# Removing and moving waits between the gathers of a graph kernel's edge loop

## The chip, the cores and the metric

The kernel runs on one core of a Trainium2 chip. The metric is the time of one execution on the device in microseconds (us). TensorE is PE in the profile, VectorE DVE, ScalarE ACT, GpSimd POOL and SyncE SP.

## The reference

Two graph layers over 6250 nodes with 64 features and 206250 edges. The part that this change touches is the second one, over the edges (`src`, `dst` are sorted by `dst`):

```python
out = jnp.concatenate([x[row], edge_attr], axis=1)
out = jax.nn.selu(out @ W1a + b1a) @ W1b + b1b
summed = jax.ops.segment_sum(out, col, num_segments=x.shape[0])
```

with `row` the source and `col` the destination of an edge, 64 features in and out. The mean over a node's edges then goes through a second small network and a layer norm.

## The kernel before, in words

The edges are cut into 202 groups of 1024 (128 partitions times 8). The first 65 groups are sorted by source earlier in the kernel (that is the POOL scatter at L994), and the last 137 groups (`NEGC`) take the way that matters here. The source half of `x[row] @ W1a` was computed per node into a table in HBM (`source_terms`), and each of the 137 groups gathers its 1024 rows of it by index.

The edge loop runs in 137 slots, h = 0 to 136, and each engine has its part of a slot written out in its own order:

- POOL issues the gathers: eight indirect DMAs per group (L1046), 128 rows of 256 bytes each, into one of six buffers. Group g is gathered two slots ahead: `gather_next` waits until `window_sums(g - 3)` is done (`seg_ready` at g - 2), until the buffer is free (`z_made`) and until the indices are there (`idx_made`).
- PE turns the edge features (`turn_attr`, L1696), multiplies them (`attr_product`, L1704, which sets `z_ready`), and sums a group's messages into a window of destinations (`window_sums`, L1712, the last but a small piece of a slot, which sets `seg_ready`).
- ACT moves what PE turned (L1287) and computes the two halves of selu (L1294, L1296).
- DVE adds the gathered rows to the product (`add_terms`, L2273), makes the one-hot window (L2279), the message (L2286) and adds PE's window sums to the accumulator (L2293).

Between these lies the work on the 169 *units* of sorted edges. Each of 173 unit steps belongs to a slot, spread evenly over slots 4 to 110: 66 slots have two steps, 41 have one, in the repeated pattern two, two, one, two, one. Slots 111 to 136 have none (there the final node stage runs beside the groups). A step on PE is `unit_sums` (L1753), `spread_lanes` (L1729) and `unit_product` (L1739 and L1743, which set `unit_z`). ACT then makes the unit's selu (L1315, L1317), and DVE makes lanes (L2309, L2311, L2312) and the unit's message (L2319). In a slot, PE's order is: first step, `attr_product(h + 1)`, `turn_attr(h + 2)`, second step if there is one, `window_sums(h)`.

All engines meet by semaphores alone. PE raises one with the last matmul of each such group. POOL's gathers carry waits of their own between the eight DMAs (`AT_START` is 3, so after the third and after the sixth): `SLOT_STEPS[g - 2]` names the unit steps of the slot in which group g is gathered, and the waits are for the `unit_product` of these steps.

Of the kernel before, what the change touches and what calls it, by code (L numbers as in the profile page):

```python
# [100 lines left out]
def splits_of(m):  # L101
    return m + 1 if m < POOL_SPLITS else POOL_SPLITS + 3 * (m - POOL_SPLITS + 1)
# [23 lines left out]
UNITS = NTILES // UT  # L126
# [4 lines left out]
AT_START = 3  # L131
# [63 lines left out]
def build(nc, x, src, dst, edge_attr, Wl1, bl1, Wr1, Wl2, bl2, Wr2, Wout, bout,  # L195
# [17 lines left out]
    with ExitStack() as ctx:  # L213
# [300 lines left out]
        unit_z, UNIT_Z = h_split, splits_of(NSB - 1)  # L514
# [338 lines left out]
        def _(pool):  # L853
# [181 lines left out]

            def gather(g, k, width=EJ, steps=()):
                for j in range(width):
                    if g == 1 and j == 2 * AT_START:
                        pool.wait_ge(attr_turned, 1)
                    if g == 2 and j == AT_START:  # L1040
                        pool.wait_ge(z_ready, 1)
                    if len(steps) >= 1 and j == AT_START and 2 <= steps[0] < UNITS + 2:
                        pool.wait_ge(unit_z, UNIT_Z + steps[0] - 1)
                    if len(steps) == 2 and j == 2 * AT_START and 2 <= steps[1] < UNITS + 2:
                        pool.wait_ge(unit_z, UNIT_Z + steps[1] - 1)
                    pool.indirect_dma_start(  # L1046
                        out=gath[k][:, j * F:(j + 1) * F], out_offset=None, in_=p_d,
                        in_offset=bass.IndirectOffsetOnAxis(ap=src_cur[k][:, j:j + 1], axis=0)).then_inc(gath_in[k], 16)

            def gather_next(g, k, width=EJ, steps=()):  # L1050
                pool.wait_ge(z_made, g - DEEP + 1)
                pool.wait_ge(idx_made, g + 1)
                pool.wait_ge(seg_ready, g - 2)
                pool.sem_inc(pool_at, 1)
                gather(g, k, width, steps)
# [3 lines left out]
                pool.memset(msg_p[i][:, :, F:F + 1], 1.0).then_inc(unit_set, 1)  # L1059
            for k in range(DEEP):  # L1060
                pool.wait_ge(idx_made, k + 1)
                if k >= 3:
                    pool.wait_ge(seg_ready, k - 2)
                gather(k, k)
            for g in range(DEEP, NEGC):
                gather_next(g, g % DEEP, edges_of(g), SLOT_STEPS[g - 2])
# [1404 lines left out]
```

## Time and profile before

| | |
|---|---|
| time, median of 3 runs | 3019.26 us (3009.71 to 3029.93) |
| the profiled execution | 3009.71 us, span 3007.9 us |
| PE busy | 2271.1 us (76%) |
| DVE busy | 1635.8 us (54%) |
| ACT busy | 1027.1 us (34%) |
| POOL busy | 1808.8 us (60%) |
| mean granted TensorE clock | 0.854 |
| edge loop | from 1301 us to 2994 us of the span |

The busy time of PE is the sum of its matmul records, whose ends are modelled, and in this loop an engine that is idle is often waiting for a semaphore from another. So what one reads is the time at which an instruction could begin, the idle time before it, and what other engines did in that time.

### The profile page before, as it was taken

The numbers are of one execution on the slowest core, as the hardware profiler recorded it, in microseconds if no ns is written. First come the engines' busy times: TensorE is split into PE (matmuls) and PEld (weight loads), VectorE is DVE, ScalarE is ACT, GpSimd is POOL, SyncE is SP. The second block draws the span as 40 slices with busy tenths as digits, with TensorE's granted clock in tenths as the row PEclk, the third lists the DMA queues.
The fourth block names the chain that finished last, engine by engine and source line by source line (L and its number), as shares of the span: only waits on it lengthen the run. The fifth ranks groups of instructions, "written<-read, shape, count | busy, mean of one in ns | idle before, by whom it ended". The sixth has DMA issues, their size and how long they took to land. (4 is left out here: it accounts for less than half of the span.)

```text
span 3007.9 us, 54310 instructions
## 1 busy us (share of the span) xinstructions
PE 2271.1 (76%) x19234; PEld 1639.2 (54%) x19234; DVE 1635.8 (54%) x3324; ACT 1027.1 (34%) x2325; POOL 1808.8 (60%) x1854
## 2 busy tenths in 40 slices
PE   2998989987798887935778777777777777765653
PEld 1554555543454444534666666666666666655643
DVE  6897989962444434443555555555555555542432
ACT  3776767640000000032333333333333333322222
POOL 5436656754566566656666565666666566666664
PEclk9999999987899989957887888889888888885655
DMA  7475879625477655424333233233333323322111
GB/s 258 168 234 157 249 227 252 179 66 130 161 210 213 210 169 168 128 64 114 62 62 61 59 62 60 60 62 62 61 60 61 61 59 61 62 53 47 44 41 40
DMA packets 524467, 342.65 MB, mean 114 GB/s; under 512 B 398996, under 2 KB 476495, under 8 KB 520781
## 3 DMA queue, kind: packets, MB, share of 16 engines
q1 hardware_dynamic: 413715, 268.37, 32.3%
q0 software_dynamic: 54240, 57.31, 8.5%
q10 hardware_dynamic: 56250, 13.52, 2.3%
q8 instruction: 160, 2.62, 0.4%
q14 instruction: 102, 0.84, 0.1%
HBM read 201.55 MB, written 137.36 MB: 113 GB/s over the span
## 5 line engine op out<-in xcount | busy, mean ns | idle before, releaser
L1046 POOL DMA_INDIRECT A_sb<-source_terms,src_cur x1092 | 1041.3, 954 | 647.4 <-issue 289.3
L994 POOL DMA_INDIRECT sorted_edges<-pm_row,pm_to x520 | 561.6, 1080 | 319.7 <-issue 145.1
L1936 DVE TENSOR_TENSOR arena<-iota_code,arena 128x2048 f16<-128x2048 f16 (+1 forms) x392 | 436.5, 1179 | 53.6 <-PE cnt_ps L1481 49.1
L1140 ACT ACTIVATE A_sb<-cnt_ps 128x392 f32 (+1 forms) x784 | 385.0, 498 | 175.7 <-PE cnt_ps L1481 109.3
L1610 PE MATMUL agg_ps<-A_sb,arena 128*128 128x448 f16 x1911 | 405.1, 366 | 47.7 <-issue 47.1
L1481 PEld LDWEIGHTS cnt_ps<-arena 128*128 128x128 f16 x3136 | 197.6, 102 | 251.7 <-issue 191.3
L1481 PE MATMUL cnt_ps<-arena 128*128 128x98 f16 x3136 | 288.7, 217 | 59.2 <-ACT A_sb L1140 35.5
L1610 PEld LDWEIGHTS agg_ps<-A_sb,arena 128*128 128x128 bf16 x1911 | 188.7, 100 | 234.6 <-issue 86.5
L1704 PE MATMUL cnt_ps<-Wedge,A_sb 128*128 128x128 f32 x1092 | 232.4, 359 | 98.8 <-issue 83.8
L1743 PE MATMUL u_ps<-arena 128*128 128x64 bf16 x4017 | 208.0, 196 | 120.8 <-issue 120.1
L1315 ACT ACTIVATE A_sb<-u_ps 128x256 f32<-128x256 f32 x169 | 65.0, 385 | 636.4 <-PE u_ps L1743 403.6
L1704 PEld LDWEIGHTS cnt_ps<-Wedge,A_sb 128*128 128x128 f32 x1092 | 194.1, 254 | 133.9 <-issue 118.9
L2309 DVE TENSOR_TENSOR pm_row<-agg_ps,arena 128x768 f32<-128x768 f32 x112 | 107.1, 956 | 274.5 <-PE v_ps L1729 166.4
L1753 PE MATMUL agg_ps<-pm_row,A_sb 128*65 128x192 f32 x896 | 196.7, 370 | 75.5 <-issue 35.5
L1488 PE MATMUL agg_ps<-A_sb,arena 128*65 128x448 f16 x686 | 251.5, 367 | 0.0
L1487 PE MATMUL agg_ps<-A_sb,arena 128*128 128x448 f16 x686 | 251.0, 366 | 0.0
L1743 PEld LDWEIGHTS u_ps<-arena 128*128 128x128 bf16 x4017 | 178.8, 100 | 127.2 <-issue 122.2
L1712 PE MATMUL agg_ps<-A_sb 128*65 128x48 f32 x2184 | 178.0, 239 | 82.2 <-DVE A_sb L2286 52.9
L2293 DVE TENSOR_TENSOR A_sb<-A_sb,agg_ps 65x192 f32 (+1 forms) x306 | 84.1, 275 | 247.6 <-remote 199.1
L1712 PEld LDWEIGHTS agg_ps<-A_sb 128*65 128x65 f32 x2184 | 164.7, 155 | 97.2 <-DVE A_sb L2286 56.8
L1753 PEld LDWEIGHTS agg_ps<-pm_row,A_sb 128*65 128x65 f32 x896 | 133.2, 158 | 121.7 <-issue 94.8
L1287 ACT ACTIVATE A_sb<-t_ps 128x512 f32<-128x512 f32 x137 | 81.1, 592 | 252.1 <-remote 147.3
(313 smaller groups left out, 3543.4 us busy)
## 6 DMA issues: line engine op xcount, KB each, us to landing
counts_matrix<-A_sb SPq DMA_DIRECT2D x12, 5488.0 KB
A_sb<-counts_matrix SPq DMA_DIRECT2D x12, 5488.0 KB
arena<-in_edge_attr_dram SPq DMA_DIRECT2D x90, 256.0 KB
sorted_edges<-zrow SPq DMA_DIRECT2D x13, 1716.0 KB
arena<-sorted_edges SPq DMA_DIRECT2D x169, 128.0 KB
A_sb<-source_terms,src_cur POOLq DMA_INDIRECT x1092
overlapping_rows<-A_sb SPq DMA_DIRECT2D x1, 13056.0 KB, 39.4
A_sb<-in_edge_attr_dram SPq DMA_DIRECT2D x46, 256.0 KB
```

The source lines that it names most:

```text
L994: pool.indirect_dma_start(out=sorted_d, out_offset=bass.IndirectOffsetOnAxis(ap=pm_to[:, k, j:j + 1], axis=0), in_=pm_row[:, k, j, :], in_ ...
L1046: pool.indirect_dma_start(out=gath[k][:, j * F:(j + 1) * F], out_offset=None, in_=p_d, in_offset=bass.IndirectOffsetOnAxis(ap=src_cur[k][: ...
L1140: act.activation(Asb(half)[:, :, bass.ds((b * BG + k) * GROUP, GROUP)].rearrange("p b (w j) -> p b w j", j=PAIR), cnt_ps[k % 2][:, 0:SUB * ...
L1481: ins = pe.matmul(cnt_ps[k % 2][:, c * CODES:(c + 1) * CODES], lane_hot[:, at + c // 2, :, c % 2], code_hot[:, at + c // 2, :, c % 2], sta ...
L1487: pe.matmul(agg_ps[:, 0:SBN], X12[:, blk, :], rhs, start=(blk == 0), stop=(blk == SRC_BLOCKS - 1), skip_group_check=True)
L1488: ins = pe.matmul(agg3_ps[0:F + 1, 0:SBN], X3[:, blk, :], rhs, start=(blk == 0), stop=(blk == SRC_BLOCKS - 1), skip_group_check=True)
L1610: ins = pe.matmul(agg_ps[:, 0:SBN], Hsb[:, part, blk, :], Asb(half)[:, blk, :], start=False, stop=(part == 2), skip_group_check=True)
L1704: ins = pe.matmul(cnt_ps[h % 2][:, c * P:(c + 1) * P], attrT[h % RING][:, c * P:(c + 1) * P], Wedge[:, :], start=True, stop=True)
L1712: ins = pe.matmul(agg3_ps[0:F + 1, 0:WIN], msg[h % RING][:, j, :], hot[h % RING][:, j, :], start=(j == 0), stop=(j == edges_of(h) - 1))
L1743: ins = pe.matmul(u_ps[:, j * F:(j + 1) * F], lane_p[u % 2][:, a, j * P:(j + 1) * P], P3[:, 2 * b + a, part, :], start=False, stop=(part = ...
L1753: ins = pe.matmul(agg_ps[0:F + 1, 0:PWIN], msg_p[u % 2][:, j, :], hot_p[u % HOT_RING][:, j, :], start=(j == 0), stop=(j == UT - 1), skip_g ...
L1936: ins = dve.tensor_tensor(hot_rows[:, slots], iota_code[:, 0:n, :].unsqueeze(1).to_broadcast([P, AT_ONCE * SUB // 2, n, 2]), turned[:, bas ...
```

## The change

It edits two places in POOL's program, and nothing else. In `gather` it takes out the waits after the sixth DMA of group 1 and after the third DMA of group 2 and every wait for the first unit step of a slot. In slots with two steps it puts a wait for `z_ready` at g after the third DMA, which is `attr_product(g - 1)`, PE's next piece after the first step in the same slot. The wait after the sixth DMA for the second step stays. In slots with one step no wait is left between the eight DMAs. In the start of the loop it takes out the waits of groups 3 to 5 for `window_sums(k - 3)`.

```diff
             def gather(g, k, width=EJ, steps=()):
                 for j in range(width):
-                    if g == 1 and j == 2 * AT_START:
-                        pool.wait_ge(attr_turned, 1)
-                    if g == 2 and j == AT_START:
-                        pool.wait_ge(z_ready, 1)
-                    if len(steps) >= 1 and j == AT_START and 2 <= steps[0] < UNITS + 2:
-                        pool.wait_ge(unit_z, UNIT_Z + steps[0] - 1)
+                    if len(steps) == 2 and j == AT_START:
+                        pool.wait_ge(z_ready, g)
                     if len(steps) == 2 and j == 2 * AT_START and 2 <= steps[1] < UNITS + 2:
                         pool.wait_ge(unit_z, UNIT_Z + steps[1] - 1)
                     pool.indirect_dma_start(
...
             for k in range(DEEP):
                 pool.wait_ge(idx_made, k + 1)
-                if k >= 3:
-                    pool.wait_ge(seg_ready, k - 2)
                 gather(k, k)
             for g in range(DEEP, NEGC):
                 gather_next(g, g % DEEP, edges_of(g), SLOT_STEPS[g - 2])
```

## Rows read from the trace of the kernel before

**Rows 1.** The waits of slots 6 to 109: us in total, times, longest

```profile
ACT A_sb L1315 <- PE u_ps L1743: 400.4, 134, 8.4
POOL A_sb L1046 <- PE u_ps L1743: 217.6, 131, 3.3
...
POOL A_sb L1046 <- remote: 71.8, 41, 2.2
```

**Rows 2.** The gathers' own line: durations ns, and who waited for them

```profile
L1046 POOL DMA_INDIRECT A_sb<-source_terms,src_cur x1092: 942/947/4000, 1301.6 to 2988.9; - x182
...
who waited for it (us, times):
  DVE cnt_ps L2273: 14.5, 4
```

**Rows 3.** Timeline, PE in slots 61 and 62: start, us, what, idle before

```profile
2096.92 1.09 PE L1712 MATMUL agg_ps<-A_sb 128*65 128x48 f32 x16
...
2099.50 0.39 PE L1729 MATMUL v_ps<-A_sb,pick 8*128 8x128 bf16 x4
...
2101.55 0.19 PE L1743 MATMUL u_ps<-arena 128*128 128x64 bf16 x1 [0.49 <-issue]
2102.96 0.26 PE L1743 MATMUL u_ps<-arena 128*128 128x64 bf16 x3 [1.22 <-issue]
...
2113.28 1.15 PE L1712 MATMUL agg_ps<-A_sb 128*65 128x48 f32 x16
```

**Rows 4.** Timeline, POOL over slots 60 to 62

```profile
2088.30 0.94 POOL L1046 DMA_INDIRECT A_sb<-source_terms,src_cur  x1 [1.62 <-PE u_ps L1743]
...
2095.90 0.94 POOL L1046 DMA_INDIRECT A_sb<-source_terms,src_cur  x1 [1.64 <-PE u_ps L1743]
...
2104.65 0.95 POOL L1046 DMA_INDIRECT A_sb<-source_terms,src_cur  x1 [0.30 <-issue]
2107.77 0.95 POOL L1046 DMA_INDIRECT A_sb<-source_terms,src_cur  x1 [2.17 <-PE u_ps L1743]
```

**Rows 5.** Timeline, DVE and ACT at the end of that run of gathers

```profile
2107.27 0.96 DVE L2309 TENSOR_TENSOR arena<-agg_ps,arena 128x768 f32<-128x768 f32 x1 [4.44 <-remote]
2107.53 0.39 ACT L1315 ACTIVATE A_sb<-u_ps 128x256 f32<-128x256 f32 x1 [7.17 <-PE u_ps L1743]
```

**Rows 6.** Timeline, PE: the ends of slots 60 and 63

```profile
2088.29 1.15 PE L1712 MATMUL agg_ps<-A_sb 128*65 128x48 f32 x16
...
2124.51 1.20 PE L1712 MATMUL agg_ps<-A_sb 128*65 128x48 f32 x16
```

**Rows 7.** Timeline, slots 111 to 115 (no unit steps): POOL, first and last of a run

```profile
2711.23 0.95 POOL L1046 DMA_INDIRECT A_sb<-source_terms,src_cur  x1 [3.76 <-ACT src_cur L1280]
...
2730.02 0.95 POOL L1046 DMA_INDIRECT A_sb<-source_terms,src_cur  x1 [0.30 <-issue]
2734.74 0.95 POOL L1046 DMA_INDIRECT A_sb<-source_terms,src_cur  x1 [3.77 <-remote]
```

**Rows 8.** Timeline, the same stretch, PE and ACT

```profile
2721.51 0.60 PE L1696 MATMUL t_ps<-ident,A_sb 128*128 128x128 f32 x4
2735.90 2.00 PE L1712 MATMUL agg_ps<-A_sb 128*65 128x48 f32 x16 [11.69 <-DVE A_sb L2286]
...
2734.01 0.60 ACT L1287 ACTIVATE A_sb<-t_ps 128x512 f32<-128x512 f32 x1 [9.41 <-remote]
```

**Rows 9.** Timeline, POOL in the first slots of the loop

```profile
1301.62 1.00 POOL L1046 DMA_INDIRECT A_sb<-source_terms,src_cur  x1 [0.46 <-issue]
...
1330.47 0.95 POOL L1046 DMA_INDIRECT A_sb<-source_terms,src_cur  x1 [0.31 <-issue]
1343.43 4.00 POOL L1046 DMA_INDIRECT A_sb<-source_terms,src_cur  x1 [12.02 <-PE agg_ps L1712]
```

**Rows 10.** Timeline, PE and ACT in the first slots

```profile
1319.47 1.06 PE L1696 MATMUL t_ps<-ident,A_sb 128*128 128x128 f32 x4
1330.41 2.08 PE L1704 MATMUL cnt_ps<-Wedge,A_sb 128*128 128x128 f32 x8 [9.88 <-issue]
...
1329.76 0.60 ACT L1287 ACTIVATE A_sb<-t_ps 128x512 f32<-128x512 f32 x1 [12.21 <-remote]
```

**Rows 11.** Timeline, DVE: two `add_terms`

```profile
2091.18 0.68 DVE L2273 TENSOR_TENSOR cnt_ps<-cnt_ps,A_sb 128x512 f32<-128x512 f32 x1
...
2098.20 0.68 DVE L2273 TENSOR_TENSOR cnt_ps<-cnt_ps,A_sb 128x512 f32<-128x512 f32 x1
```

**Rows 12.** Busy us by stretch, granted clock, DMA: slots 6 to 109, then 114 to 134

```profile
1401.70:2694.40 1292.70, 1000.20 (x10058) 831.03 (x10057) 677.03 (x1254) 435.65 (x1084) 788.26 (x832) 0.87 0.30 61
2737.70:2987.90 250.20, 133.22 (x844) 123.98 (x844) 80.72 (x199) 63.29 (x138) 161.99 (x169) 0.59 0.19 41
```

## What the change will do to the time

> **What bounds the kernel now.** I read the list of waits first, then the gathers' own line, then timelines of a few slots, engine beside engine, and last the busy time by stretch. The change edits POOL alone, so the first question is whether anybody waits for the gathered rows. Hardly: over 1092 gathers, `add_terms` waited for them 14.5 us in 4 places [rows 2]. In mid-loop they are early. The last gather of group 62 starts 1.26 us after the one at 2088.30, so it ends at 2090.5 [rows 4], and `add_terms(62)` starts at 2098.20 [rows 11], 7.7 us later. The slots from 6 to 109 take 1292.7 us, or 12.4 us each, and POOL needs eight times 1.25 us in each (0.95 us a gather and 0.30 us to the next). That is 10.0 of 12.4 us, so POOL keeps up, and its 788.26 us of busy time are less than PE's 1000.20 [rows 4, 12]. So earlier rows buy nothing in themselves. What the three waits give back on POOL is idle time, 217.6 us on `unit_z` [rows 1], and none of it is on the path.
>
> The bound is the round trip PE to ACT and DVE and back: ACT's L1315 alone waits 400.4 us for PE's `unit_product` in 134 places [rows 1]. Look at what these waits are made of. In slot 62 the last `spread_lanes` matmul starts at 2099.50 and lasts 0.39 us, but DVE's L2309, which waits for it, begins at 2107.27 [rows 3, 5]. That is 7.4 us after the work seems done. PE itself limps through `unit_product` meanwhile, one to three matmuls at a time with gaps of 0.49 to 1.22 us put down to issue [rows 3]. What else goes on is a run of eight gathers with no pause longer than 0.30 us, from 2095.90 to 2105.60 [rows 4]. DVE and ACT start 1.7 and 1.9 us after its end.
>
> It is the same wherever POOL runs long. Slots 112 and 113 have no waits between gathers: a run of sixteen from 2711.23 to 2730.97 [rows 7]. PE's L1696 starts at 2721.51 and lasts 0.60 us, and ACT's L1287, which waits for it, begins at 2734.01, 3.0 us after the run's end. PE is then idle 11.69 us [rows 8]. In the loop's start a run of 24 goes from 1301.62 to 1331.42 [rows 9], L1696 ends at 1320.5, and ACT sees it at 1329.76 [rows 10].
>
> So I read it thus: **while POOL issues gathers back to back, what PE signals reaches nobody after the first few us, and it is let through when POOL pauses.** Why is not in the trace; that it goes with the runs is. From where in a run it sets in I can only bound: in slot 62 the signal given at 2099.89 is 4.0 us into the run and held; in slot 112 the one at 2722.1 is 10.9 us in and held. The waits that the change takes out are the pauses. They cost POOL time that nobody needs and give PE's signals a way out.
>
> By the Trainium skill, page "SBUF — State Buffer", section "SBUF: two separate sides", PE never waits on another engine's access and only DVE and GpSimd can lock each other out. By that rule POOL's runs could not hold PE back, and removing waits would be free; the delay of 7.4 us beside a run of eight is the row that speaks against it, whatever path it takes.
>
> **The change part by part.**
>
> *One-step slots (41 of them): the wait after the third gather goes.* Take slots 60 to 62. Group 63 is gathered in the one-step slot 61 and today pauses 1.64 us at 2095.90 [rows 4]. Without it the run begins at 2088.30 with the last two of group 62, goes on with the eight of group 63 and is ten long, 12.5 us, to 2100.5. The one-step slot starts at 2089.4 and takes 8.6 us now (2089.44 to 2098.01) [rows 6, 3]. Its own signals, `unit_z`, `z_ready`, `attr_turned`, are given 4 to 7 us into that run, so they are held until its end and 1.7 to 3.0 us more [rows 5, 8], up to 2102.2 to 2103.5, that is 12.8 to 14.1 us after the slot's start. PE limps as it does in slot 62 now. So the one-step slot takes about 14 us, 5.4 more than now. The run of eight that hits the next slot is broken in return: by then POOL must wait for `window_sums(61)`, so group 64 starts after a pause. That slot takes 16.4 us now (2098.01 to 2114.43), and slot 63, a two-step slot without such a run, 11.3 us (to 2125.7) [rows 3, 6]: 5.1 us are to be had. I don't give it all of them. ACT and DVE begin it with a backlog, as the signals of the slot before reach them only at its start. That costs nothing if the chain hides beside the slot's own start, and the whole 5.1 us if it does not hide at all; I take 2 us, below the middle, since PE can begin with what it already has. Sum for a pair: plus 5.4, minus 5.1, plus 2 is 2.3 us, and 41 times 2.3 us is **94 us**. Ends: 0 (the run only moves) and the case of runs that join, below.
>
> *Two-step slots (66): the first wait moves from `unit_product` to `attr_product`.* POOL's pause gets longer by PE's next piece. In slot 62 that is L1704, after the product. Group 64's fourth gather was let go at 2107.77 and would be let go about a us later. The group's second wait comes later still and sets its end, and its rows are early, as those of group 62 are by 7.7 us, so this costs 0. The longer pause may help PE's signals out: 0 to minus 0.3 us a slot, 20 us at most. I take 0, since the pause at the wait is enough today.
>
> *The loop's start.* The two waits in groups 1 and 2 never stopped POOL: its first 24 gathers are 1.25 us apart [rows 9]. Without the wait of groups 3 to 5 the run is 48 long, from 1301.6 to 1361.7, and the pause of 12.02 us at 1331 to 1343 [rows 9] goes. In this pause PE's signals come through, which starts slots 0 and 1. Held until the run's end plus 3.0 us, slot 0 would start at 1364.7 instead of 1334.4, 30 us late; but then the rows of six groups are there, and slots 1 to 5 run without gathers beside them. Two stalls of about 9 us like that of [rows 10] would be gone from them. So 30 less 18 is **12 us** more; the ends are minus 10 and plus 30.
>
> *Slots 111 on:* no wait is touched. 0.
>
> Sum: 94 + 12 = 106 us on the profiled execution of 3009.7 us, of which 3007.9 us are span, so 3116 us. The median of the runs is 9.6 us above that execution, so I say 3126 us.
>
> **The rivals.**
>
> *A, the runs join (worse).* If `seg_ready` of slot 61 gets through early in the run, POOL doesn't stop between groups 63 and 64, and the run is two, eight and three long, 13 gathers or 16.3 us. Its end plus 3.0 us is 19.3 us after its beginning, 18.2 after the slot's. A pair is then 18.2 + 11.3 = 29.5 us against 25.0 now, plus 4.5, and the granted clock can fall towards the 0.59 of the late slots, where runs of sixteen are the rule [rows 12], which lengthens PE's pieces. 41 times 4.5 is 185, with 12 for the start 197 and some for the clock: 3220 us. For it: such runs are seen in slots 112 to 115. Against: `window_sums(61)` is given over 8 us into the run.
>
> *B, nothing changes.* The run of eight moves from the two-step slot to the one-step slot and costs it the same 5 us, the backlog hides, and the start is even; or the late signals have a cause other than POOL's runs, and the gathers just come a few us before they are needed, as they do now. 3019 us. For it: POOL's total work is the same. By the page's rule above this is what would happen.
>
> *C, faster.* Today two runs delay each pair, one of five gathers (2088.30 to 2094.3) and one of eight; afterwards there is one of ten. If the delay goes by the number of runs, with the 1.7 to 3.0 us after each end as its price, each pair saves one such tail. It takes effect if the one-step slot lengthens by less than the 5.1 us that the next one gets back. At 3.0 us in its place each pair saves 2.1 us, so 41 of them 86 us, against 12 more at the start: 2945 us. Against: ten gathers last 12.5 us, which is longer than the whole slot that they lie beside.
>
> *The change does nothing:* not for the one-step slots, as each of these waits stopped POOL (131 stops for 1.66 us each on average) [rows 1].
>
> **How the numbers follow.** The forecast has a chance of 0.50, A 0.20, B 0.18 and C 0.12. A measurement of this kernel can tell about 1% from no change, so slower means above 3049 us: the forecast and A, 0.70. Within 1% is B, 0.18. Faster is C, 0.12. The range is to leave out C and the upper part of A: from 3000 (B, with a start that gains 10 and some of the longer pauses' gain) to 3215. The forecast alone would lie between 3050 and 3180.
>
> **What would show it.** Right: in one-step slots POOL's gathers stand 1.25 us apart, eight or ten at a time, then a pause before the next group that ends on PE's L1712; the slots, from one L1712 to the next, go from 8.6 and 16.4 us to about 14 and 13. ACT's L1315 waits longer in total than 400 us. In the start POOL runs 48 gathers without a pause and ACT's second L1287 comes late. `add_terms` still waits for hardly any rows. Wrong: if runs of ten stand beside PE signals that are seen at once, the reading of the runs falls, and with it the forecast; if the pair stays at 25 us, B was right.

## The result and the profile after

| | before | after |
|---|---|---|
| median of 4 runs each | 3014.49 us (3004.01 to 3029.93) | 3117.88 us (3112.62 to 3122.37) |
| ratio, 95% interval | | 1.0338 (1.0288 to 1.0389) |
| profiled execution, span | 3007.9 us | 3122.4 us |
| mean granted TensorE clock | 0.854 | 0.818 |

The change costs 3.4%. The forecast was 3126 us. So the sum came out within 8 us, but, as the parts below show, not by the parts that were added up; that the total fits so well is in good part luck.

I cut both traces by the ends of `window_sums`, which end the slots; as the ends of matmuls are modelled, an end is here the start of the last of its matmuls plus 0.1 us. All lines of the second half of the kernel stand six lower after (four for the gathers, now L1042): `turn_attr` L1690, `attr_product` L1698, `window_sums` L1706, `spread_lanes` L1723, `unit_product` L1733 and L1737, `unit_sums` L1747; ACT's unit line is L1309, DVE's lane lines are L2303 to L2306 and `add_terms` is L2267.

| stretch or mean slot | before, us | after, us |
|---|---|---|
| first gather to the end of slot 5 | 100.1 | 96.4 |
| slots 6 to 109 | 1292.6 | 1415.7 |
| slots 110 to 136 | 299.8 | 300.6 |
| one-step slot | 9.12 | 16.09 |
| two-step slot after a one-step slot | 15.94 | 10.71 |
| two-step slot after a two-step slot | 12.07 | 14.36 |

The means are over slots 9 to 109: 39, 39 and 23 of them. The stretches explain the 114.5 us between the spans: 123.1 - 3.7 + 0.8, less 5.9 us by which the first gather comes earlier, before anything that was changed. Within the 123.1 us, the pairs (a one-step slot and the next) got 1.74 us longer, and 39 of them give 68 us; the two-step slots after two-step slots got 2.29 us longer, and 23 of them give 53 us.

Here is one one-step slot after, number 61, from 2142.17 to 2157.53. POOL first (timeline: start, duration, what, and in brackets the idle time before it and what ended it):

```profile
2141.54 0.95 POOL L1042 DMA_INDIRECT A_sb<-source_terms,src_cur  x1 [1.10 <-PE u_ps L1737]
2142.80 0.95 POOL L1042 DMA_INDIRECT A_sb<-source_terms,src_cur  x1 [0.30 <-issue]
...
2152.84 0.96 POOL L1042 DMA_INDIRECT A_sb<-source_terms,src_cur  x1 [0.30 <-issue]
2158.66 0.95 POOL L1042 DMA_INDIRECT A_sb<-source_terms,src_cur  x1 [4.86 <-DVE cnt_ps L2267]
```

It is the run of ten that the prediction drew, from 2141.54 to 2153.80, and behind it a pause of 4.86 us. [rows 4] had the same stretch cut in two by a pause of 1.64 us. The profile puts the pause of 4.86 us down to `add_terms` (L2267), but group 64 needs only `add_terms(58)`, done long before; what it had still to wait for is `window_sums(61)`, as forecast. Now PE, ACT and DVE in the same slot:

```profile
2147.11 0.58 PE L1698 MATMUL cnt_ps<-Wedge,A_sb 128*128 128x128 f32 x3
2147.93 0.27 PE L1698 MATMUL cnt_ps<-Wedge,A_sb 128*128 128x128 f32 x1 [0.24 <-issue]
...
2150.09 0.35 PE L1698 MATMUL cnt_ps<-Wedge,A_sb 128*128 128x128 f32 x1 [0.97 <-issue]
...
2153.64 0.46 PE L1690 MATMUL t_ps<-ident,arena 128*128 128x128 f32 x1 [1.59 <-issue]
...
2155.75 1.99 PE L1706 MATMUL agg_ps<-A_sb 128*65 128x48 f32 x16 [0.33 <-issue]
```

```profile
2155.90 0.39 ACT L1309 ACTIVATE A_sb<-u_ps 128x256 f32<-128x256 f32 x1 [9.58 <-remote]
```

```profile
2146.26 0.69 DVE L2280 SCALAR_TENSOR_TENSOR A_sb<-cnt_ps,A_sb 128x512 f32<-128x512 f32 x1 [0.85 <-issue]
```

`unit_product` ended on PE at 2147.3 by the profile, and ACT, which by then waits for nothing else, begins at 2155.90, 8.6 us later and 2.1 us after the last gather of the run. That is 13.7 us into the slot; the prediction had put these signals at 12.8 to 14.1. PE limps through nine matmuls from 2147.9 to 2154.1, as it did in slot 62 before [rows 3]. In that limp the granted clock falls from 2.4 to 1.2 GHz (1.00 and 0.50 in the third column from the right of these stretches of 1 us), and comes back 13 us later:

```profile
2151.00:2152.00 1.00, 0.56 (x4) 0.31 (x3) 0.00 (x0) 0.00 (x0) 0.70 (x2) 1.00 0.01 2
2153.00:2154.00 1.00, 0.36 (x2) 0.38 (x3) 0.00 (x0) 0.00 (x0) 0.80 (x1) 0.50 0.20 33
2164.00:2165.00 1.00, 1.00 (x7) 1.00 (x6) 0.43 (x1) 0.42 (x1) 0.00 (x0) 0.50 0.00 0
2166.00:2167.00 1.00, 1.00 (x10) 0.85 (x8) 0.00 (x0) 0.96 (x3) 0.69 (x2) 1.00 0.08 16
```

So `window_sums` takes 1.99 us for 1.09 to 1.20 [rows 3, 6].

Two things in this slot say more than the row of ACT alone. First, once PE had begun `unit_sums` at 2144.04, it waited for nobody. `window_sums(61)` needs the message that DVE's L2280 finished at 2146.95, and it began 8.8 us later, after gaps that are all put down to issue, that is, to nothing that the profile shows PE waiting for. Over the 39 one-step slots the message was ready 8.9 us on average before `window_sums` began. In such a slot issue gaps take 4.0 us (1.2 before), the wait of `unit_sums` for DVE's lanes 2.0 us (0.8 before), and PE is at 1.2 GHz for 7.7 us (1.8 before). So the end of the slot did not wait for ACT's late start; PE's own limp ran beside it.

Second, the signal is late where it is given. The trace also records when a semaphore is raised. The one of `unit_product` was raised at 2155.88, 0.02 us before ACT began, and those of PE's next three pieces at 2155.97, 2156.03 and 2156.08, though by the profile these pieces ended at 2151.06, 2154.10 and 2155.42. Over slots 6 to 109, the 888 raises by PE on record stand up to 8.6 us behind the modelled ends (1.0 us on average, 1.1 in the kernel before), and none by ACT, DVE or POOL stands more than 0.02 us behind. As PE's ends are modelled, this cannot tell whether its work was late or only the raise.

The waits of slots 6 to 109 after (us in total, times, longest):

```profile
ACT A_sb L1309 <- PE u_ps L1737: 408.0, 127, 4.8
ACT A_sb L1309 <- remote: 386.1, 41, 9.8
...
DVE pm_row L2303 <- PE v_ps L1723: 209.2, 87, 5.1
...
POOL A_sb L1042 <- PE cnt_ps L1698: 153.3, 64, 4.0
PE agg_ps L1747 <- DVE arena L2306: 133.2, 64, 2.4
POOL A_sb L1042 <- DVE cnt_ps L2267: 131.3, 27, 5.0
...
PE t_ps L1690 <- issue: 70.6, 94, 1.8
```

ACT's wait for the unit's product is 408.0 us put down to PE and 386.1 to "remote", a source that the profile does not name (41 times, as many as there are one-step slots), 794 us in sum. The 400.4 us of [rows 1] were not all of it before either, as the kernel before has this row too:

```profile
ACT A_sb L1315 <- remote: 232.7, 34, 8.4
```

So the wait grew from 633 to 794 us, a quarter and not a doubling. POOL's first wait is now the one on `attr_product` (L1698), 64 times. And `add_terms` still waits for hardly any rows, 12.9 us in 3 places over the whole loop.

Busy time and clock of slots 6 to 109 after (PE, PEld, DVE, ACT, POOL with their instructions, granted clock, DMA share, GB/s), against the first row of [rows 12]:

```profile
1392.10:2807.80 1415.70, 1118.32 (x10058) 908.00 (x10056) 684.39 (x1253) 430.11 (x1084) 790.52 (x831) 0.78 0.28 55
```

PE did the same 10058 matmuls in 1118 us instead of 1000, at 0.78 instead of 0.87. Its idle time is as long as before, 297 us for 292, but of another kind: the gaps put down to issue fell from 232 to 160 us, and the waits for DVE's lanes (L2306, before the change L2312) rose from 44 to 133. Read alone, this says that the clock took nearly the whole 123 us. An experiment below speaks against that in part of the slots.

### The profile page after: what moved, and what is told of

Read it like the earlier page. It is cut to its first block and busy times, and to the rows that moved or that the text cites. A ratio compares the mean times of both kernels' runs of the same rounds, so it can differ in the third digit from the quotient of the medians.

```text
span 3122.4 us, 54307 instructions
## 1 busy us (share of the span) xinstructions
PE 2382.0 (76%) x19234; PEld 1705.5 (55%) x19234; DVE 1643.9 (53%) x3324; ACT 1022.1 (33%) x2325; POOL 1807.6 (58%) x1854
## 3 DMA queue, kind: packets, MB, share of 16 engines
q0 software_dynamic: 54240, 57.31, 8.4%
## 5 line engine op out<-in xcount | busy, mean ns | idle before, releaser
L1042 POOL DMA_INDIRECT A_sb<-source_terms,src_cur x1092 | 1046.0, 958 | 762.9 <-issue 278.9
L1309 ACT ACTIVATE A_sb<-u_ps 128x256 f32<-128x256 f32 x169 | 65.1, 385 | 798.1 <-PE u_ps L1737 408.0
L1747 PE MATMUL agg_ps<-pm_row,A_sb 128*65 128x192 f32 x896 | 230.7, 417 | 86.1 <-DVE arena L2306 82.7
L1698 PE MATMUL cnt_ps<-Wedge,A_sb 128*128 128x128 f32 x1092 | 220.0, 347 | 90.0 <-issue 75.6
L1706 PE MATMUL agg_ps<-A_sb 128*65 128x48 f32 x2184 | 210.9, 261 | 97.8 <-issue 53.6
L1706 PEld LDWEIGHTS agg_ps<-A_sb 128*65 128x65 f32 x2184 | 195.1, 178 | 126.0 <-issue 69.5
L2303 DVE TENSOR_TENSOR pm_row<-agg_ps,arena 128x768 f32<-128x768 f32 x112 | 107.2, 957 | 243.1 <-PE v_ps L1723 209.2
L1698 PEld LDWEIGHTS cnt_ps<-Wedge,A_sb 128*128 128x128 f32 x1092 | 184.4, 247 | 91.4 <-issue 76.1
L2313 DVE SCALAR_TENSOR_TENSOR A_sb<-u_ps,A_sb 128x256 f32<-128x256 f32 x169 | 71.2, 421 | 288.3 <-ACT A_sb L1311 283.8
L1747 PEld LDWEIGHTS agg_ps<-pm_row,A_sb 128*65 128x65 f32 x896 | 148.9, 175 | 133.1 <-issue 98.1
L1737 PE MATMUL u_ps<-arena 128*128 128x64 bf16 x4017 | 199.4, 205 | 0.0
L1737 PEld LDWEIGHTS u_ps<-arena 128*128 128x128 bf16 x4017 | 194.1, 108 | 9.2
L1733 PE MATMUL u_ps<-Wedge,arena 128*128 128x128 f32 x676 | 188.4, 368 | 0.6 <-issue 0.6
```

The source lines that it names most:

```text
L1042: pool.indirect_dma_start(out=gath[k][:, j * F:(j + 1) * F], out_offset=None, in_=p_d, in_offset=bass.IndirectOffsetOnAxis(ap=src_cur[k][: ...
L1698: ins = pe.matmul(cnt_ps[h % 2][:, c * P:(c + 1) * P], attrT[h % RING][:, c * P:(c + 1) * P], Wedge[:, :], start=True, stop=True)
L1706: ins = pe.matmul(agg3_ps[0:F + 1, 0:WIN], msg[h % RING][:, j, :], hot[h % RING][:, j, :], start=(j == 0), stop=(j == edges_of(h) - 1))
L1737: ins = pe.matmul(u_ps[:, j * F:(j + 1) * F], lane_p[u % 2][:, a, j * P:(j + 1) * P], P3[:, 2 * b + a, part, :], start=False, stop=(part = ...
L1747: ins = pe.matmul(agg_ps[0:F + 1, 0:PWIN], msg_p[u % 2][:, j, :], hot_p[u % HOT_RING][:, j, :], start=(j == 0), stop=(j == UT - 1), skip_g ...
```

## The experiments

Ratios are to the kernel before on the same chip, with a 95% interval; chips differ (the kernel before had medians of 3008 to 3061 us), so the slot means of a run are compared with those of a run on its own chip where there is one. The first four ran together, beside a median of 3061.25 us for the kernel before.

**One edit at a time.** The start alone:

```diff
-                    if g == 1 and j == 2 * AT_START:
-                        pool.wait_ge(attr_turned, 1)
-                    if g == 2 and j == AT_START:
-                        pool.wait_ge(z_ready, 1)
...
-                if k >= 3:
-                    pool.wait_ge(seg_ready, k - 2)
```

> The kernel before with only the edits of the loop's start: the two waits in groups 1 and 2 and the wait of groups 3 to 5 for seg_ready are gone, so that 48 gathers may run on. The forecast priced this at 12 us more, between 10 less and 30 more. The trace of the changed kernel has its start 4 us shorter (from the first gather to the end of window_sums(5) 96.4 us for 100.1). Theory (signals of PE are held while POOL issues gathers back to back, but slots without gathers beside them make up for it): -10 to +5 us against before, so about 3010 us. Rival (the start costs what the forecast said and the changed kernel's 4 us came from elsewhere): +12 us or more, about 3027.

Measured: 3054.67 us, ratio 0.9971 (0.9948 to 0.9993), so 9 us less. The forecast of 12 us more falls.

The one-step slots' wait alone:

```diff
-                    if len(steps) >= 1 and j == AT_START and 2 <= steps[0] < UNITS + 2:
+                    if len(steps) == 2 and j == AT_START and 2 <= steps[0] < UNITS + 2:
```

> The kernel before with only the one-step slots' wait for unit_z taken out; the two-step slots keep their first wait on the unit's product, and the start keeps its waits. Theory (the runs of gathers that lose their pause hold PE's signals): one-step slots go from 9.1 to about 16 us, the slots after them from 15.9 to about 11, together +1.7 us a pair, 41 pairs, +71 us, 3086 us; the two-step slots that follow a two-step slot stay at 12.1 us. Rival (one cause for all: the lengthened one-step slots shift every later run, so the two-after-two slots get slower here too): +105 to +125 us, about 3130, with two-after-two slots near 14 us.

Measured: 3132.17 us, ratio 1.0226 (1.0185 to 1.0267), so 69 us more. The size is the theory's, the shape is the rival's. Against the start-only kernel on the same chip, the pair went from 25.41 to 26.08 us and the two-step slot after a two-step slot from 12.56 to 14.09. So it is this edit that lengthens a slot in which no wait was touched.

The two-step slots' wait alone:

```diff
+                    if len(steps) == 2 and j == AT_START:
+                        pool.wait_ge(z_ready, g)
-                    if len(steps) >= 1 and j == AT_START and 2 <= steps[0] < UNITS + 2:
+                    if len(steps) == 1 and j == AT_START and 2 <= steps[0] < UNITS + 2:
```

> The kernel before with only the two-step slots' first wait moved from the unit's product to z_ready(g), which is given by the slot's own attr_product; the one-step slots keep their wait, the start keeps its own. Forecast of the prediction: 0 to -20 us. Theory after seeing the changed kernel (the moved wait joins the first three gathers of a group to the three after them less well placed, and the 2.3 us that each two-after-two slot got slower there belong to this edit): +50 to +60 us, about 3070, with two-after-two slots near 14 us. Rival (they belong to the one-step edit): 0 within 10 us, about 3015, with two-after-two slots at 12 us.

Measured: 3081.02 us, ratio 1.0066 (1.0036 to 1.0095), so 20 us more, between the two. The moved wait is not free, and it isn't the main part either: two-step slots after two-step slots stand at 13.27 us here, 12.56 in the start-only kernel. The three edits alone sum to -9 + 69 + 20 = 80 us, all together give 3.38% or some 103: some 20 us would arise only where they meet. The intervals of the four ratios together allow about 23 us either way, so this rest is hardly shown.

**A pause that waits for nothing.** The changed kernel with four iota instructions in the one-step slots, where the wait had been:

```diff
+                    if len(steps) == 1 and j == AT_START and 2 <= steps[0] < UNITS + 2:
+                        for _ in range(4):
+                            busy()   # iota of 560 columns into one of two scratch buffers
```

> The changed kernel, with a pause in POOL's gathers put back in the one-step slots at the place of the wait that was taken out, but one that waits for nothing of PE: four small iota instructions (560 columns each, about 0.6 us each from the 0.55 us of one of 512) into buffers that nobody reads. They issue no DMA for some 2.5 us. Theory (what holds PE's signals is the back-to-back issue of gathers, and any gap in the issue lets them out): most of the one-step part comes back, 50 to 70 us less than the changed kernel, 3050 to 3070. Rival 1 (a pause helps only where it ends with PE's signal, so that PE has given it when the pause begins): 0 to 20 us less. Rival 2 (any POOL instruction holds the signals, DMA or not): 0 or more, up to 41 times 2.5 = 100 us more.

Measured: 3088.95 us, ratio 1.0093 (1.0062 to 1.0124). Against the 1.0338 of the changed kernel, which was measured on another chip, that is 2.4% or 75 us back, about what the one-step edit had cost. One-step slots are at 9.61 us and the slots after them at 16.54, in the old order. So the wait was worth its pause in the gathers, not its signal, and a POOL busy with iota lets PE's signals through. Rivals 1 and 2 fall.

**What of the gathers holds PE?** The next four ran together, beside 3008.21 us for the kernel before. First, small rows:

```diff
-                        out=gath[k][:, j * F:(j + 1) * F], out_offset=None, in_=p_d,
+                        out=gath[k][:, j * F:(j + 1) * F] if g < DEEP else gath[k][:, j * F:j * F + 2], out_offset=None, in_=p_d,
```

> The changed kernel, but from group 6 on each gather brings 2 of the 64 values of a row (8 bytes for 256): the same number of instructions and of rows, a thirty-second of the data. The rest of the gathered rows is left out, so only time can be read. Theory (issuing the gathers holds PE's signals, not the data that they move): within 1% of the changed kernel, ratio 1.02 to 1.04 to the kernel before, one-step slots still near 16 us. Rival (the data on the DMA engines or in SBUF is what holds them): most of the loss and part of what the kernel before loses too comes back, ratio 0.97 or less.

Measured: 3117.75 us, ratio 1.0382 (1.0309 to 1.0455), slots at 16.38, 10.36 and 14.47 us. The software queue moved 24.17 MB instead of the 57.31 MB of the kernel before (the scatters of an earlier stage, unchanged, are the rest), in the same 54240 packets. The amount of data isn't it.

Then no gathers at all, POOL busy with other work:

```diff
-                    pool.indirect_dma_start(
-                        out=gath[k][:, j * F:(j + 1) * F], out_offset=None, in_=p_d,
-                        in_offset=bass.IndirectOffsetOnAxis(ap=src_cur[k][:, j:j + 1], axis=0)).then_inc(gath_in[k], 16)
+                    busy()
+                    busy()
+                    pool.sem_inc(gath_in[k], 16)
```

> The changed kernel with no gathers in the edge loop: each is replaced by two iota instructions of 560 columns (about 1.2 us together, near the 1.25 us from one gather to the next), so that POOL is as busy, in runs as long, but issues no DMA. The gathered rows are left out. Theory (the DMA issue holds PE's signals): signals arrive at once, slots take what the least disturbed ones of the kernel before take (8.6 us one-step, 11.3 us two-step; 41 x 8.6 + 63 x 11.3 = 1065 us for slots 6 to 109 in place of 1293), and the slots from 110 on get shorter as well: ratio 0.88 to 0.93 to the kernel before. Rival (any busy POOL holds them): ratio 1.02 or more. Rival 2 (there is no holding; the delays have a cause outside POOL): 1.00 to 1.03, slots as in the changed kernel.

Measured: 2540.04 us, ratio 0.8445 (0.8382 to 0.8507). Slots 6 to 109 (columns as above), and PE's idle time in them:

```profile
1360.80:2302.30 941.50, 836.50 (x10057) 719.19 (x10055) 667.05 (x1253) 434.37 (x1082) 913.91 (x1673) 0.99 0.27 56
```

```profile
PE agg_ps L1759 <- DVE A_sb L2299: 102.2, 117, 1.3
PE t_ps L1727 <- DMA arena<-sorted_edges: 1.4, 3, 1.0
PE agg_ps L1759 <- DVE arena L2318: 1.0, 1, 1.0
```

POOL is busier than with gathers (914 us of 941), and PE has not one gap over 0.15 us put down to issue. None of its 979 semaphore raises on record there stands more than 0.02 us behind its end. In the kernel before there are these, over slots 6 to 109, the largest first:

```profile
PE u_ps L1743 <- issue: 120.1, 171, 1.2
PE agg_ps L1753 <- issue: 59.5, 55, 1.3
PE cnt_ps L1704 <- issue: 47.3, 91, 1.2
PE agg_ps L1753 <- DVE arena L2312: 44.3, 23, 2.4
```

So the indirect DMAs are what makes PE limp and its signals late, and neither their bytes nor a busy POOL. These kernels do not separate POOL's work of issuing a gather from the packets and the semaphore raises that each gather brings, as all three went together; where I say issue below, it stands for the three. The two rivals fall, and the size was a surprise: the theory had named 0.88 at best. The sum for the mid slots had been 1065 us, at 8.6 us for a one-step slot and 11.3 for every two-step slot; they took 941.5, with means of 7.7 us for one-step slots, 9.0 for the slots after them and 11.2 for the other two-step slots. So most of the miss is that slots after one-step slots need 9.0 and not 11.3.

**More waits.** Two kernels with additional waits in the same fashion:

```diff
+                    if len(steps) == 0 and g >= DEEP and j == AT_START:
+                        pool.wait_ge(z_ready, g)
+                    if len(steps) == 0 and g >= DEEP and j == 2 * AT_START:
+                        pool.wait_ge(attr_turned, g + 1 if g < NEGC - 1 else NEGC)
```

> The kernel before with two waits more in every group that is gathered in a slot without unit steps (from slot 111 on and in slot 4): z_ready(g) after its third gather and attr_turned(g + 1) after its sixth. They break the runs of sixteen. Theory: in 300 us of 26 late slots, 11.5 us each, PE's signals come through at the breaks and each slot loses 1 to 3 us of its 11.5; minus 25 to minus 75 us, ratio 0.975 to 0.992. Rival (these slots are bound by the gathers themselves, eight times 1.25 us, and a wait between them costs): 0 to +50 us, ratio 1.00 to 1.015.

Measured: 3002.42 us, ratio 1.0003 (0.9968 to 1.0038). Its timeline of POOL in the late slots shows why it tells nothing of the theory:

```profile
2737.21 0.94 POOL L1050 DMA_INDIRECT A_sb<-source_terms,src_cur  x1 [0.30 <-issue]
2741.81 0.94 POOL L1050 DMA_INDIRECT A_sb<-source_terms,src_cur  x1 [3.66 <-remote]
...
2754.34 0.94 POOL L1050 DMA_INDIRECT A_sb<-source_terms,src_cur  x1 [0.30 <-issue]
2757.65 0.95 POOL L1050 DMA_INDIRECT A_sb<-source_terms,src_cur  x1 [2.37 <-remote]
```

Between the pauses stand eleven gathers 1.25 us apart, and at least fifteen before 2738: there, the signals had been given before POOL came to the new waits. A wait for something that is there is no pause.

The second had this in addition:

```diff
+                    if len(steps) == 1 and j == 2 * AT_START:
+                        pool.wait_ge(attr_turned, g + 1 if g < NEGC - 1 else NEGC)
```

> The kernel of e7_late_waits with one wait more in the one-step slots: attr_turned(g + 1) after the group's sixth gather, which breaks the run of five there (and, where it reaches into the next slot, the run of eight) once more. Theory: runs of five hold what PE signals in their second half, and breaking them shortens the one-step slot or the one after it by about 0.5 to 2 us, 41 times: 20 to 80 us less than e7_late_waits. Rival (the wait is let go late, the last two gathers slide into the two-step slot and make its run of eight or ten): 0 to 40 us more than e7_late_waits.

Measured: 3005.11 us, ratio 1.0006 (0.9972 to 1.0039). Against the kernel without this wait (3002.42 us) that is nothing beyond noise. The theory, 20 to 80 us less, falls; the rival, 0 to 40 more with more runs of eight, fits at its lower end: there are 51 runs of five and 28 of eight (65 and 20 before).

**Pauses by time, everywhere.** The last four kernels ran beside 3055.36 us (three of them) and 3055.80 us (the last) for the kernel before. The kernel before with a pause in POOL's stream after every second gather, and with a thin one between all:

```diff
+                    if g >= DEEP and j in (2, 4, 6):
+                        busy(560)
```

> The kernel before with all its waits, and from group 6 on one iota of 560 columns (about 0.6 us, read by nobody) after every second gather of a group, so that no more than two gathers stand back to back. Theory (a run must be broken before it is about 2.5 us old, and a gap of 0.6 us lets PE's signals out): slots of all kinds lose most of their stalls until POOL itself bounds them, eight times 1.25 and three times 0.7 us or 12.1 us a slot where it now waits for nobody; two-step slots after one-step slots fall from 15.9 to 13 us, slots 110 to 136 stay near 11.5 to 12; ratio 0.97 to 0.99. Rival (a gap of 0.6 us is too short to let anything out, only POOL gets slower): one-step and two-step slots as before or longer, ratio 1.01 to 1.04.

```diff
+                    if g >= DEEP and j > 0:
+                        busy(160)
```

> The kernel before with all its waits, and from group 6 on one iota of 160 columns (about 0.2 us) between any two gathers of a group: the same runs, thinner. Theory (what counts is an unbroken gap in the issue of at least about half a us): no gain, POOL is busy 7 times 0.25 us longer in each group, ratio 1.00 to 1.03. Rival (what counts is how dense the gathers are issued, so thinning them by a fifth helps as much as a pause of the same sum): ratio 0.96 to 0.99.

Measured: 3026.07 us, ratio 0.9889 (0.985 to 0.9928), and 3024.60 us, ratio 0.99 (0.9866 to 0.9933). Both are faster than the kernel before and than the changed one, though each adds work on POOL and removes nothing. They are the best versions that compute the whole result here. But in the first, where no more than four gathers stand together, two-step slots after one-step slots still take 15.90 us, where 13 had been expected. PE's gaps in it, slots 6 to 109:

```profile
PE u_ps L1750 <- DVE A_sb L2330: 73.6, 30, 4.0
PE u_ps L1754 <- issue: 40.8, 73, 1.2
...
PE agg_ps L1764 <- issue: 34.8, 54, 1.3
```

The gaps put down to issue sum to 130 us for 232 in the kernel before; in their place PE waits for DVE. And the second, where a gather follows the last after 1.40 us instead of 1.25, gained as much. So the theory of the second, that only an unbroken gap of half a us counts, falls, and its rival, that it counts how dense the gathers are issued, came out.

**The clock.** The changed kernel with more columns for PE in the place of the limp:

```diff
+                    if len(SLOT_STEPS[h - 1]) == 1:
+                        ins = pe.matmul(cnt_ps[h % 2][:, c * P:512], attrT[h % RING][:, c * P:(c + 1) * P],
+                                        Wedge[:, :].unsqueeze(1).to_broadcast([P, 4 - c, P]), start=True, stop=True, skip_group_check=True)
+                        continue
```

> The changed kernel, with the four matmuls of attr_product in the one-step slots made wider: matmul c writes the columns from c*128 to 512 instead of 128 columns, and the next one overwrites what it wrote too much, so the result and the number of instructions are the same, and PE has 768 columns more to do (about 1.6 us at the 0.27 us that 128 columns take). They stand where PE limps, one matmul at a time with 0.2 to 1 us of nothing between them, and where the granted clock then falls from 2.4 to 1.2 GHz for 12.0 of the pair's 26.8 us (8.3 of 25.1 us in the kernel before). Theory (the clock is the main part of the loss: pairs and two-after-two slots differ between the two kernels by 0.2 to 0.4 us for each us at the low level): the wider matmuls hide in the gaps, the time at 1.2 GHz falls below 8 us a pair, and the kernel gets 20 to 80 us faster than the changed one, ratio 1.01 to 1.03 to the kernel before. Rival (the low clock is only a sign of PE's idle time and costs nothing itself): 0 to +65 us (41 times 1.6) against the changed kernel, ratio 1.034 to 1.055.

Measured: 3162.83 us, ratio 1.0345 (1.0314 to 1.0376), as the changed kernel. Slots 6 to 109:

```profile
1426.00:2848.50 1422.50, 1106.00 (x10057) 864.26 (x10055) 680.83 (x1253) 429.01 (x1084) 791.54 (x831) 0.85 0.28 55
```

The clock did rise, from 0.78 to 0.85, nearly the 0.87 of the kernel before, and the time did not follow: 1422.5 us for 1415.7, on a chip on which the kernel before takes 41 us more. Some 65 us of PE's work were added, by the estimate of 1.6 us a slot, and they may hide what the clock gave back in the one-step slots and those behind them. They are not in the two-step slots after two-step slots, though: there the time at 1.2 GHz fell from 5.8 to 3.6 us and PE's busy time by 0.9 us, but its idle time rose by 0.8, and the slot stayed at 14.2. So in these slots the low clock is mostly a companion of the loss; in the others its share is open. The forecast of 20 to 80 us back falls, and the result lies in the rival's range.

**Half the gathers.** The kernel before with four gathers per group:

```diff
+                    if g >= DEEP and j % 2 == 1:
+                        continue
```

> The kernel before with all its waits, but from group 6 on only every second gather of a group is issued (four for eight); the rest of the rows is left out. So far: with no gather at all slots 6 to 109 take 941.5 us for 1292.6, so each of the 832 gathers in them costs 0.42 us on average; and with no run longer than four gathers those slots still take 1294.1 us. Theory of the prediction (only what PE signals later than some 2.5 us into a run is held, so runs of one to three hold next to nothing): nearly all of the 351 us come back, slots 6 to 109 at 950 to 1000 us, ratio 0.85 to 0.88. Rival (every gather costs PE about the same, in whatever run it stands): half comes back, slots 6 to 109 at 1100 to 1140 us, ratio 0.91 to 0.94.

Measured: 2543.71 us, ratio 0.8314 (0.8258 to 0.837). Slots 6 to 109, and PE's gaps there:

```profile
1422.00:2367.80 945.80, 838.04 (x10057) 720.06 (x10055) 668.23 (x1252) 429.65 (x1081) 393.88 (x416) 0.99 0.35 68
```

```profile
PE agg_ps L1755 <- DVE A_sb L2295: 100.0, 105, 1.3
PE agg_ps L1755 <- issue: 4.6, 15, 0.3
```

416 gathers in these slots cost 4 us (945.8 us for 941.5 without any, on two chips), 832 cost 351 us. The ratio is better than both forecasts (0.85 to 0.88 and 0.91 to 0.94), on the side of the theory, and a fixed price per gather falls. One or two at a time with pauses of 1 to 4 us between them cost next to nothing, though 40 of PE's 896 raises on record are still over 1 us late, 1.8 us at most. This kernel changes the number of gathers and their spacing at once. That the spacing counts at the same number, the changed kernel and the two with pauses show.

## Why the prediction came out, step by step

*The reading of the bound: right in the cause.* PE's signals are late beside POOL's gathers, and the gathers are the cause; the kernels with iota in their place and with half of them show it. The rule that was set against it (the Trainium skill, "SBUF — State Buffer", section "SBUF: two separate sides"), that PE never waits on another engine's access, is not contradicted: with a POOL that writes SBUF in 914 of 941 us the delays were gone. What failed is the conclusion drawn from it, that POOL's runs could then not hold PE back at all. One reading was too wide: of the 217.6 us that POOL waits for `unit_z` [rows 1], part belongs to the wait after the sixth DMA, which stayed.

*One-step slots, 94 us forecast: the cause right, the path and the split wrong, 69 us measured.* The signals came 13.7 us into slot 61 as forecast, and 14.2 us on average over the 39. But the prediction let the held signals set the slot's length. They did not: PE's own limp did, and it ended at about the same time. What failed besides is the step that ended the slot there: `window_sums` still had to run, at the low clock, and the slot is 16 us long, not 14. The second term, 2 of the 5.1 us lost again to a backlog, failed too: the next slot fell by 5.2 us, all of it. Two misses of opposite sign, +7.0 us for the forecast +5.4 and -5.2 us for -3.1, leave the pair at 1.74 us where 2.3 were said.

*Two-step slots, 0 forecast: wrong.* This is the largest miss. The prediction took these slots as untouched by the first edit and the moved wait as free. The moved wait costs 20 us by itself. And the one-step edit lengthens two-step slots two places on, 12.56 to 14.09 us in its own kernel. For 0.9 of the 2.3 us the trace names a way: `unit_sums` starts 2.73 us into these slots instead of 1.86, behind DVE's L2306, and the wait for that went from 44.3 us in 23 places to the 133.2 us in 64 places shown above. Slots 62 and 63 after show how it starts (PE's last `spread_lanes` of slot 62, then the DVE instruction that waits for it):

```profile
2168.79 0.39 PE L1723 MATMUL v_ps<-A_sb,pick 8*128 8x128 bf16 x4
```

```profile
2169.96 0.96 DVE L2303 TENSOR_TENSOR pm_row<-agg_ps,arena 128x768 f32<-128x768 f32 x1 [5.08 <-PE v_ps L1723]
```

DVE starts 0.78 us after PE's end at 2169.18, and 0.91 us after the last of three gathers ended at 2169.05. In the kernel before the same two stood at 2113.35 and 2113.39, with the last gather's end at 2111.2. The other 1.4 us are open. PE's idle time in these slots hardly grew, from 2.2 to 2.4 us a slot; before, 1.5 us of it were issue gaps, and after, nearly all stands behind L2306. The rest of the growth is PE's busy time at the low clock (0.7 us a slot before, 5.8 after), but the wider matmuls took 2.2 us of that away and gave hardly any time back.

*The start, 12 us more forecast: wrong in sign.* It is 3.7 us less in the trace and 9 us less by experiment. The step that failed was "held until the run's end". POOL did issue 48 gathers without a pause, and ACT's moves of what PE had turned came through in the middle of them (PE first, then ACT):

```profile
1313.08 1.06 PE L1690 MATMUL t_ps<-ident,A_sb 128*128 128x128 f32 x4
...
1324.13 1.06 PE L1690 MATMUL t_ps<-ident,arena 128*128 128x128 f32 x4
...
1338.83 1.06 PE L1690 MATMUL t_ps<-ident,arena 128*128 128x128 f32 x4
```

```profile
1321.61 0.60 ACT L1281 ACTIVATE A_sb<-t_ps 128x512 f32<-128x512 f32 x1 [10.45 <-remote]
...
1336.31 0.60 ACT L1281 ACTIVATE A_sb<-t_ps 128x512 f32<-128x512 f32 x1 [4.50 <-remote]
...
1355.37 0.60 ACT L1281 ACTIVATE A_sb<-t_ps 128x512 f32<-128x512 f32 x1 [10.20 <-remote]
```

With the run lasting from 1295.7 to 1360.3, the three signals are 7.5, 11.1 and 15.5 us late, not shut out until its end, and they came through with no pause of POOL. So the damage of this long run was bounded, and I had not bounded it.

*Slots from 111 on, 0 forecast: right,* 0.8 us.

So the total of 106 us on the profiled execution, against 114.5 measured, is a sum of 94 that was 68, of 0 that was 53, and of 12 that was -4, less 6 us before anything that was changed. Misses of both signs cancelled. The 9.6 us between the profiled execution and the median did not come again either: after the change the median is 6 us below it. Rival A (runs that join) did not occur: 40 runs of ten, one of thirteen. Rival B (nothing changes) and C (fewer runs, faster) fall with the measured slots.

What stays open is the path by which an indirect DMA delays PE, and the exact condition: runs with 0.6 us gaps still hurt, four gathers in a slot of 9 us hardly do. As PE's raises on record are about 1 us late on average both before and after the change, more is hardly held in all; it seems to matter which of PE's work it falls on.

## What to carry to other kernels

Where one engine issues many indirect DMAs, look at when the others see each other's signals, not only at whether the DMAs' data is early: here the rows were hardly ever late and the gathers still cost 16% of the time. A wait that looks idle on an engine off the path can be what spaces its DMAs; before taking it out, ask what it spaces, and before adding one, whether it would ever stop the engine. Issue such DMAs spread out, and fewer of them if the rows can be had otherwise.

## What the runs showed of the hardware

- Indirect DMAs issued on POOL 1.25 us apart delay PE's own issue (gaps of 0.2 to 1.6 us between single matmuls) and what PE signals to ACT and DVE (8.6 us in slot 61). Only PE's raises of semaphores are late; those of ACT, DVE and POOL on record stand within 0.02 us of their ends. With four in place of eight per group, 15 such gaps of at most 0.3 us were left.
- It isn't the amount of data: 8 bytes a row or 256, the ratio stayed at 1.03 to 1.04. It isn't a busy POOL: 914 of 941 us busy with iota, no gap at all.
- The cost is not linear: 416 gathers 4 us, 832 gathers 351 us in slots 6 to 109, with the spacing changed along with the number. Both sides of it show there: PE's idle time, 292 us in the kernel before and 105 without gathers, and the clock, 0.87 and 0.99 (PE busy 1000 and 836 us for the same matmuls).
- The granted clock fell to 1.2 GHz while PE issued single matmuls with gaps, for some 13 us in slot 61, and on into the heavy work behind it.
